# First chunks by a second queue, zero products in the start's waits, and the last norm's step and late sums moved among the gate folds

**Profiler page.** One profiled execution on the slowest core, in us unless ns is written; L12 is line 12 of the kernel. 1 busy time (PEld: TensorE's weight loads), 2 busy tenths in 40 slices (PEclk: granted clock), 3 DMA queues, 4 the chain that ended last, 5 costly groups with the idle time before them and its releaser, 6 DMA issues.

```text
span 611.7 us, 9119 instructions; the slowest of 8 cores (606.7 to 611.7 us)
## 1 busy us (share of the span) xinstructions
PE 587.8 (96%) x2680; PEld 263.6 (43%) x2680; DVE 423.0 (69%) x689; ACT 201.2 (33%) x374; POOL 378.7 (62%) x341
## 2 busy tenths in 40 slices
PE   3799999999999999999999999999999999999995
PEld 1244444444444444444444444444444444444442
DVE  1369323577779777768777777777777769876775
ACT  0234934447842322232233223322320014400243
POOL 9200899400082197999999989989515495614950
PEclk9888999999999999999999999999999999999999
DMA  8999461599930101423423413324423739874433
GB/s 100 157 168 229 164 233 34 168 302 289 247 79 2 69 3 68 153 66 110 158 62 110 150 49 130 104 95 153 149 104 115 263 137 316 318 264 137 173 138 138
DMA packets 45105, 90.25 MB, mean 148 GB/s; under 512 B 19328, under 2 KB 26496, under 8 KB 41728
## 3 DMA queue, kind: packets, MB, share of 16 engines
q1 hardware_dynamic: 36464, 58.47, 29.6%
q0 software_dynamic: 8448, 30.94, 20.0%
q10 hardware_dynamic: 144, 0.26, 0.1%
HBM read 60.82 MB, written 23.59 MB: 138 GB/s over the span
## 4 chain that ended last, share of the span: by engine, by line
PE 93%; DMA 3%; DVE 1%; issue 1%; POOL 1%; ACT 1%; DVEq 0%; ACTq 0%; POOLq 0%
PE P L580 46%; PE P L871 24%; PE P L315 9%; PE P L467 9%; PE P L349 5%; DMA proj<-projT 3%; PE P L382 1%; POOL xf L80 0%; POOL proj L80 0%; ACT hact L617 0%; PE P L282 0%; PE P L284 0%; DVE hact L633 0%; ACT junk L766 0%; DVE xsum L204 0%
## 5 line engine op out<-in xcount | busy, mean ns | idle before, releaser
L580 PE MATMUL P<-x1t,ring 128*128 128x512 bf16 x768 | 181.6, 379 | 2.6 <-DVE ebuf L599 1.4
L204 POOL TENSOR_TENSOR ring<-ring 128x512 bf16<-128x512 bf16 x120 | 135.1, 1159 | 12.9 <-DMA ring<-wgu 9.5
L580 PE MATMUL P<-xsum,ring 128*128 128x512 bf16 x576 | 140.0, 379 | 0.0
L580 PEld LDWEIGHTS P<-x1t,ring 128*128 128x128 bf16 x768 | 75.0, 98 | 93.6 <-issue 3.9
L204 POOL TENSOR_TENSOR stage<-stage 128x512 bf16<-128x512 bf16 x60 | 68.0, 1169 | 45.5 <-DMA stage<-wd 43.6
L580 PEld LDWEIGHTS P<-xsum,ring 128*128 128x128 bf16 x576 | 56.4, 98 | 68.0 <-issue 0.4
L871 PE MATMUL P<-tbuf,hact 128*128 128x512 bf16 x384 | 83.7, 379 | 0.0
L315 PE MATMUL P<-xf,proj 128*128 128x512 bf16 x256 | 64.9, 418 | 14.0 <-DMA proj<-projT 14.0
L871 PE MATMUL P<-tbuf,sbuf 128*128 128x512 bf16 x288 | 62.8, 379 | 0.0
L595 ACT ACTIVATE ebuf<-P 128x512 f32<-128x512 f32 x48 | 28.2, 588 | 101.0 <-PE P L580 101.0
L617 ACT ACTIVATE hact<-P 128x512 bf16<-128x512 f32 x48 | 28.6, 597 | 93.6 <-PE P L580 65.3
(11 more groups left out here) (89 smaller groups left out, 673.4 us busy)
## 6 DMA issues: line engine op xcount, KB each, us to landing
tbuf<-t_hbm SPq DMA_DIRECT2D x14, 1536.0 KB, 7.3
ring<-wgu POOLq DMA_DIRECT2D x12, 1024.0 KB, 5.3
xtok_sb<-xtok SPq DMA_DIRECT2D x16, 512.0 KB, 5.3
t_hbm<-stage SPq DMA_DIRECT2D x8, 896.0 KB, 4.6
stage<-wd POOLq DMA_DIRECT2D x12, 512.0 KB, 3.6
xf<-xfm POOLq DMA_DIRECT2D x16, 256.0 KB, 25.1
x_hbm<-x1k SPq DMA_DIRECT2D x16, 256.0 KB, 4.0
xres<-x_hbm SPq DMA_DIRECT2D x16, 256.0 KB, 6.7
```

The costliest lines, as they stand in the source:

```text
L204: out[o] = (p.mark(eng, lambda e: e.tensor_tensor(d, a, b, op), *toks, *behind),)
L580: fn = lambda e, dk=dk, lhsT=lhsT, rhs=rhs: e.matmul(bank(b), lhsT, rhs, start=(start and dk == 0), stop=(stop and dk == 3), skip_group_ch ...
```

**Timings so far.**

| | before |
|---|---|
| median time | 614.08 us |
| profiled execution, its own time | 613.22 us |
| its span, slowest core (core 6) | 611.7 us |
| span of cores 0 to 7 | 609.3, 609.9, 606.7, 608.5, 610.3, 608.0, 611.7, 608.2 us |
| TensorE busy | 587.8 us (96%) |
| VectorE, GpSimd, ScalarE busy | 423.0, 378.7, 201.2 us |
| TensorE waiting for `proj` chunks | 14.0 us in 4 waits, the longest 9.6 us |
| TensorE waiting for folds and copies in gate/up | 1.4 and 1.2 us |

**Reference program.**

```python
def rfs(xw, ab, AB, gs):          # random features, 1024 of them
    dot = einsum('...d,rd->...r', xw, ab[:, None] * gs)
    corr = (0.5 * sum(xw * xw, -1))[..., None] * (ab * ab)
    return 1 / sqrt(1024) * AB * exp(dot - corr)
weights = rfs(input_weights, xis, exp(xis), proj_matrix)
feats   = rfs(x, xis, exp(xis), proj_matrix)
x = layernorm(x + einsum('bsr,or->bso', feats, weights))
gate, up = x @ wg.T, x @ wu.T     # int8 weights / 127, hidden 3072
x = layernorm(x + (silu(gate) * up) @ wd.T)
```

**Change tried.** The first chunk of x and of `proj` is fetched by SyncE's queue as float32 into a scratch area, and rounded by VectorE and ScalarE; the small `xisc` load follows them on that queue. Products of a constant with zeros into an unused bank are put before the packets of tile 0: 8, 2, 4 and 9 of them. The exponential's table is loaded after ScalarE's rounding. In gate/up `apply` moves from the middle of unit 0's first half to behind it; of the five late sums two go to GpSimd (6, 2) and three stay on VectorE, one behind unit 0 (5) and two in the middle of unit 1 (3, 4), where before there were two and two and one behind unit 1.

```diff
+    raw = at("raw", 82, 2 * 1024, F32)
...
-    t_xis = p.dma("sync", "ld_xis", xisc[:, :], xisc_h[:, :])
+    t_zeros = p.mark("vector", lambda e: e.memset(junk[:, 0:512], 0.0))
...
-    for k in range(4):
+    fp = [p.dma("sync", "ld_raw0", raw[:, 0:1024], xfm_h[:, 0:1024]),
+          p.dma("sync", "ld_raw1", raw[:, 1024:2048], projT_h[:, 0:1024])]
+    t_xis = p.dma("sync", "ld_xis", xisc[:, :], xisc_h[:, :])
+    ld_x[0, 0] = p.mark("vector", lambda e: e.tensor_copy(xf[:, 0:1024], raw[:, 0:1024]), fp[0])
+    ld_pj[0, 0] = p.mark("scalar", lambda e: e.activation(proj[:, 0:1024], raw[:, 1024:2048], AF.Copy), fp[1])
...
+    for k in range(1, 4):
         load_x(0, k)
         load_pj(0, k)
...
+    def idle(n):
+
+        for _ in range(n):
+            p.run("tensor", lambda e: e.matmul(bank(6), mhalf[:, :], junk[:, 0:512], start=True, stop=True),
+                  t_half, t_zeros)
+
+
+    IDLE = {0: 8, 2: 2, 4: 4, 6: 9}
+
     def feat_part(t, rcs, banks, mid=None, at=6):
         toks = {}
         for dk in range(DK):
             if dk == at and mid is not None:
                 mid((banks[0] + 7) % 8)
+            if t == 0 and rcs[0] == 0:
+                idle(IDLE.get(dk, 0))
...
-        if behind_three is not None:
-            behind_three()
...
-            gate_up(u, n, pr, 0, lambda: (root(), silu_table()), apply)
+            gate_up(u, n, pr, 0, lambda: (root(), silu_table()))
+            apply()
+            x_half(1, 1, (6, 2), "gpsimd")
         else:
             gate_up(u, n, pr, 0)
         if u == 1:
-            x_half(1, 1, (4, 6))
+            x_half(1, 1, (3, 4))
         gate_up(u, n, pr, 1)
         if u == 0:
-            x_half(1, 1, (5, 3))
-        if u == 1:
-            x_half(1, 1, (2,))
+            x_half(1, 1, (5,))
```

More of the change, by code:

```diff
@@ L147, in build_nc @@
     freed = {b: None for b in range(8)}
-    t_xis = p.dma("sync", "ld_xis", xisc[:, :], xisc_h[:, :])
     t_zero = p.mark("vector", lambda e: e.memset(lnst[:, 0:8], 0.0))
     t_half = p.mark("vector", lambda e: e.memset(mhalf[:, :], -0.5))
-    t_bias = p.mark("vector", lambda e: e.tensor_scalar_add(biasx[:, :], xisc[:, :], -LN32), t_xis)
+    t_zeros = p.mark("vector", lambda e: e.memset(junk[:, 0:512], 0.0))
     def load(name, dst, src, *tokens):
@@ L163, in load_x @@
         ld_x[t, k] = load(f"ld_x{t}{k}", xf[:, o:o + 1024], xfm_h[:, o:o + 1024])
-    p.mark("scalar", lambda e: e.activation(lnst[:, 8:16], lnst[:, 0:8], AF.Exp), t_zero)
     def load_pj(g, k):
@@ L170, in load_pj @@
         ld_pj[g, k] = load(f"ld_pj{g}{k}", proj[:, o:o + 1024], projT_h[:, o:o + 1024])
-    for k in range(4):
+    fp = [p.dma("sync", "ld_raw0", raw[:, 0:1024], xfm_h[:, 0:1024]),
[3 more added lines that the diff above has]
+    ld_pj[0, 0] = p.mark("scalar", lambda e: e.activation(proj[:, 0:1024], raw[:, 1024:2048], AF.Copy), fp[1])
+    t_bias = p.mark("vector", lambda e: e.tensor_scalar_add(biasx[:, :], xisc[:, :], -LN32), t_xis)
+    for k in range(1, 4):
         load_x(0, k)
         load_pj(0, k)
+    p.mark("scalar", lambda e: e.activation(lnst[:, 8:16], lnst[:, 0:8], AF.Exp), t_zero)
     for k in range(2):
@@ L585, in product, with gate_up @@
             p.run("tensor", fn, *w_sum[n, w][i], *x_op[pr][j], *tokens)
-    def gate_up(u, n, pr, w, behind_copy=None, behind_three=None):
+    def gate_up(u, n, pr, w, behind_copy=None):
         s = ORDER[n]
```

**Forecast.** TensorE, busy for 96% of the span, was taken as the bound, with time to win only where it waits or runs slowly. 614.1 - 1.5 (start) - 2.0 (gate/up) = 610.6 us, taken as 610.3 us, range 607.8 to 612.8.

**Outcome.** New time over old: 0.9942, so faster.

| | before | after |
|---|---|---|
| median time, 6 runs each | 614.32 us | 610.53 us (610.46 to 610.9) |
| ratio | | 0.9942, 95% interval 0.9930 to 0.9953 |
| profiled execution, its own time | 613.22 us | 610.9 us |
| its span, slowest core (core 6) | 611.7 us | 609.3 us |
| first product of gate/up, core 6 | 166.24 us | 165.92 us |

The account below looks back on a forecast made before the run.

Parts of the forecast that it names:

- Gate/up: First gate/up units: two TensorE waits were to shrink, by 0.6 us and 1.4 us, counted as 2.0 us.
- The first term: Gate/up's first unit: TensorE's 1.18 us wait for ScalarE's copy becomes shorter, not nothing, counted as 0.6 us.
- The second term: Gate/up: the 1.38 us wait behind two late VectorE sums should vanish, since one sum remains there: 1.4 us.
- What the forecast put at nothing: Gate/up: GpSimd gets two sums, which nobody needs for another unit; no cost was counted.
- The start: First four packets of eight products: the slowest core gains about 2 us, counted as 1.5 us for the whole.
- The step forecast: Fourth packet: TensorE is slow after a 2.96 us gap (3.44 us against 1.89); 23 zero products save about 1.5 us.
- two further terms: Start: fourth pair up to 1 us earlier; against it, core 1's later 2.0 us wait, so 1.5 us counted, not 2.
- The second queue: Start: a queue starting with the first chunks may bring the fourth pair up to 1 us earlier, bytes read unchanged.
- delay real ones: Start: zero products might hold up real products, a way to a slower time; chance of slower 0.06 overall.
- The strongest way to a slower time: Feature stage: extra activity lowers the granted clock for longer, costing 4 to 6 us, about 616 us; slower overall 0.06.

**Why the prediction was right.**

The main cause of the gain is that TensorE waits less in the first two units of gate/up. With the moves there alone the kernel took 0.9965 of the time before (0.9952 to 0.9979), 2.1 us of the full change's 3.6 (0.9942). The rest is the zero products, which keep TensorE at speed through its waits for the first chunks: with the start's edits alone (zero products and second queue) the kernel took 0.9978 (0.9966 to 0.9990), 1.3 us. The total came out right partly by luck: in both parts errors offset each other.

1. **Gate/up was forecast at 2.0 us and gave 2.1; its two terms were off against each other.** The first term is TensorE's wait of 1.18 us for ScalarE's copy, held up by the norm's step on VectorE. The forecast left half of it, because in its new place the step would stand ahead of the next half's first fold. But that fold also waits for ScalarE's copy, which ended at 175.43 us, and the step, 1.30 us long in its new place, ended at 175.43 us too: no wait was left. With this one move alone the kernel took 0.9980, 1.2 us less. The second term is the wait of 1.38 us behind the two late sums on VectorE. It was forecast to vanish and fell to 0.43 us, because the one sum that remains took 1.40 us, where the same sum had taken 0.79 us before.

   What the forecast put at nothing, when it moved two sums to GpSimd as needed by nobody for a unit, is that VectorE's sums wait for GpSimd's work, as all 97 sums in the traces do that start beside it. The sum that remains starts at 180.92 us, while GpSimd makes a sum from 179.65 to 181.77 us, and ends at 182.32, 0.55 us behind it. So it was before the change, on the same core:

```profile
171.07 2.12 POOL L204 TENSOR_TENSOR x1t<-x1t 128x1024 bf16<-128x1024 bf16 x1
...
171.79 1.95 DVE L506 TENSOR_SCALAR x1k<-z,lnst 128x1024 bf16<-128x1024 f32 x1
...
182.65 1.58 POOL L642 TENSOR_TENSOR hact<-ebuf,hact 128x512 bf16<-128x512 f32 x1
...
183.32 1.46 DVE L204 TENSOR_TENSOR x1t<-x1t 128x1024 bf16<-128x1024 bf16 x1
```

   The norm's step ends at 173.74 us, 0.55 us behind GpSimd's sum (173.19), and the second late sum at 184.78 us, 0.55 us behind GpSimd's product (184.23). With 0.68 us, what a sum takes while GpSimd is idle, the sum that remains would by estimate have ended at 181.60 us, before TensorE's last products ahead of the wait were done (182.63), and the wait would have vanished as forecast. No run took GpSimd's sums away alone to show this.

2. **The start was forecast at 1.5 us and gave 1.3, all of it by the zero products.** The step forecast was that TensorE is slow after its wait for the fourth pair of chunks, and that zero products prevent this. It held. On some cores the granted clock was at 0.50 behind that wait, and the eight products took up to 3.57 instead of 1.89 us. The length of the wait alone does not tell which: before the change core 1 was slow behind 2.21 us and core 2 was not behind 2.29 us. With the moves in gate/up alone two cores had it, those with the latest chunks, and they were the slowest, with spans of 610.0 and 609.6 us against 604.0 to 606.8 us of the other six. With these moves, all zero products and the chunks by the queue as before, no core had it, and the spans were 604.3 to 607.5 us. Averaged over the executions, the zero products there made the slowest core 1.5 us faster and the average core 0.4 us: they are worth little on a typical core and 1.2 to 1.3 us on the one that sets the time. The Trainium skill, page "TensorE: Matmul & The Clock Gate", section "What's actually happening", has the idle array at 1.2 GHz and the busy one at 2.4 GHz; the rows agree (0.50 behind the wait, and twice the time per product).

   The size came out near because two further terms offset each other. The forecast counted on earlier chunks, which did not come (point 3), and took off about as much because core 1 waits 2.0 us later on, where it expected an earlier arrival to meet data that come no sooner. That wait is not for data. It is for a copy on ScalarE (`sbc`), which on core 1 starts at 69.16 us, when ScalarE is done with two squarings that it began at 65.56 us right behind its earlier work. Nor does the wait take back what is won at the start: with the moves in gate/up alone the fourth packets were done at times from 21.06 to 25.95 us, and the wait was 2.0 us on all eight cores.

   What this wait does cost the forecast and the change both passed over: behind it TensorE is slow on some cores again. Cores 0 and 1 before the change, with the same wait:

```profile
70.64 2.96 PE L349 MATMUL P<-iw,proj 128*128 128x512 bf16 x13 [2.02 <-ACT sbc L287]
69.88 4.65 PE L349 MATMUL P<-iw,proj 128*128 128x512 bf16 x13 [2.02 <-ACT sbc L287]
```

   With all zero products and the old queue four of eight cores still have the slow form, 4.60 or 4.65 us. Whether zero products there would win it back was not tried.

3. **The second queue was forecast to bring the fourth pair up to 1 us earlier, and brought nothing.** On the slowest core the fourth chunk of `proj` landed at 22.0 us where it had landed at 21.9, and the fourth packet starts at 22.12 us where it started at 22.01. Without zero products the kernel with the second queue took 0.9965, exactly what it took without either; with zero products it made 0.9945 with the old queue and, measured apart, 0.9942 with the new one. The first pair even came into use later, at 11.12 for 9.57 us, and the timeline of core 6 after the change shows where that went:

```profile
5.84 0.69 DVE L174 CAST xf<-raw 128x1024 bf16<-128x1024 f32 x1 [3.94 <-DMA raw<-xfm]
...
8.63 1.28 ACT L175 ACT_TABLE_LOAD   x1 [8.63 <-DMA raw<-projT]
...
9.92 1.06 ACT L175 ACTIVATE proj<-raw 128x1024 bf16<-128x1024 f32 x1
...
10.89 0.19 ACT L180 ACTIVATE lnst<-lnst 128x8 f32<-128x8 f32 x1
```

   The unrounded weights land at 8.63 us, 0.9 us ahead of the old first packet; then ScalarE loads a table for 1.28 us, because the exponential that used to load it in idle time now stands behind the rounding, and rounds for 1.06 us, to 10.98 us. (The profile names the exponential behind it, which ends at 11.08 us, as what released TensorE.) On this core it costs nothing, because the fourth pair, not the first, sets the end. On cores 0 and 2 it was otherwise: there the fourth chunk of `proj` had landed at about 20.0 and 19.7 us, but TensorE went without a pause from the late first packet through the later packets and zero products and began the fourth only at 21.23 and 20.77 us. So the late first packet and the zero products did delay real ones there, as the forecast feared, by about 1 us, on cores that did not set the time. The Trainium skill, page "ScalarE: Activation LUTs", section "What ACT_TABLE_LOAD costs", gives about 1283 ns for the load; the trace agrees with 1.28 us.

4. **The strongest way to a slower time, a lower granted clock for longer in the feature stage, shows in the pair of traces, but no trace puts it on the change.** From 26 to 72 us the granted clock was lower after the change on all eight cores: 0.88 for 0.90 to 0.91 on one die, 0.96 to 0.98 for 0.99 to 1.00 on the other. Core 7 before:

```profile
26.00:72.00 46.00, 46.00 (x195) 19.94 (x194) 29.92 (x40) 26.94 (x32) 11.99 (x11) 0.90 0.92 196
```

   and after:

```profile
26.00:72.00 46.00, 46.00 (x190) 19.72 (x189) 28.84 (x39) 26.16 (x31) 11.00 (x10) 0.88 0.91 195
```

   That is five products fewer in the stretch, some 1.1 us at 0.22 us each. It is also why the traces seemed to show no gain at the start: on the slowest core 1.45 us were won by 24 us, and 0.32 us were left at the first product of gate/up. But with the norm's step alone moved, without any zero products, core 7 shows the same 190 products and 0.88 in this stretch; the other cores of its die have 0.88 too, the other die 0.97 to 0.98. And in the two profiles with all zero products on the chip where the start was tested by itself, all cores had 1.00 from 26 to 66 us. So the clock there differs between chips and executions, and the forecast's bad case of 4 to 6 us, for which it gave no row, was not seen.

**What to carry to other kernels.**

Where several cores run the same program, look at the spread between them: a wait for data that makes TensorE's clock fall on one core sets the time of all, and cheap filler products in that wait pay on the worst core, though the traces of most cores show no gain. A long VectorE step is best put where the next fold waits for another engine anyway: its end, not its length, decides what it costs. Sums handed from VectorE to GpSimd are not free for VectorE: look at what GpSimd is doing when VectorE's next sum starts, since here the sum ended only 0.55 us behind it. And a transfer made faster ahead of the one that sets the end buys nothing: ask first which pair of chunks the next stage waits for last.

**What was unexpected in the hardware.**

- A sum on VectorE that starts while GpSimd is at work ends 0.54 to 0.56 us behind the end of that work. This holds for all 97 such sums that the eight traces record singly from 163 to 192 us, on every core; they took 0.79 to 1.64 us. The 77 that started with GpSimd idle took 0.68 or 0.69 us. The norm's step goes the same way: it took 1.95 us in its old place and 1.30 us in its new one on most cores, depending on when GpSimd was done. VectorE's folds, which read a bank of products, took 0.68 or 0.69 us either way.
- The stretches of lower clock after the start show a granted clock of 0.81 on cores of one die and about 1.00 on the other die (core 6 before: 0.81 from 32 to 38 us, 0.98 and 1.00 from 38 to 44 us, 0.81 again from 46 us). The Trainium skill, page "TensorE: Matmul & The Clock Gate", section "Seeing it yourself", tells of a current limit at 13/16, 0.81, that holds a whole die while a dense load lasts. The trace agrees on the value and on the die; it differs in that the clock came back to 1.00 several times while the products went on, and stayed there on core 6 from 68 to 300 us.
- The fourth packet, which waits for the last pair of chunks, started anywhere from 19.3 to 23.5 us, from one core and execution to the next, with the same loads in the same order.
